# Leaving out the last chunk's update of the running attention state

**Trace summary.** One profiled execution on the slowest core, in us unless ns is written; L12 is line 12 of the kernel. 1 busy time (PEld: TensorE's weight loads), 2 busy tenths in 40 slices (PEclk: granted clock), 3 DMA queues, 4 the chain that ended last, 5 costly groups with the idle time before them and its releaser, 6 DMA issues.

```text
span 359.5 us, 11462 instructions
## 1 busy us (share of the span) xinstructions
PE 337.2 (94%) x4375; PEld 306.9 (85%) x4375; DVE 220.3 (61%) x710; ACT 174.9 (49%) x401; POOL 130.0 (36%) x130
## 2 busy tenths in 40 slices
PE   7999999999999999999999999999989999999910
PEld 6788999888999988889998889999889899999910
DVE  4758985466766546786644568756766554555415
ACT  3885442478344147844414784432345556655600
POOL 4000833210187321017832020645137576455430
PEclk9999999999999999999999999999999999999985
DMA  7963332430001000000100006200556677776129
GB/s 244 303 255 138 145 141 80 177 131 27 9 27 50 17 2 2 0 13 26 44 16 11 0 2 177 77 26 28 162 175 187 176 218 222 191 219 195 35 71 280
DMA packets 32790, 38.67 MB, mean 108 GB/s; under 512 B 4156, under 2 KB 25041, under 8 KB 31713
## 3 DMA queue, kind: packets, MB, share of 16 engines
q1 hardware_dynamic: 26992, 31.76, 28.2%
q0 software_dynamic: 2272, 4.46, 3.6%
q10 hardware_dynamic: 3472, 1.71, 1.6%
HBM read 22.91 MB, written 15.47 MB: 107 GB/s over the span
## 4 chain that ended last, share of the span: by engine, by line
PE 85%; DVE 6%; DMA 4%; issue 2%; ACT 1%; DVEq 1%; SPq 1%; POOLq 0%; POOL 0%; ACTq 0%
PE ps L1212 9%; PE ps L1163 9%; PE ps L1393 9%; PE ps L1409 9%; PE ps L1254 8%; PE ps L1190 8%; PE ps L1219 8%; PE ps L1079 6%; PE ps L1081 6%; PE ps L1080 6%; PE ps L1172 2%; DMA zin<-zbuf 2%; PE ps L1244 2%; DMA ident<-c_ident 1%; PE ps L1380 1%
## 5 line engine op out<-in xcount | busy, mean ns | idle before, releaser
L666 ACT ACTIVATE hT<-ps,b1t 128x128 f32<-128x128 f32 x156 | 44.5, 369 | 36.9 <-PE ps L1393 36.9
L445 POOL TENSOR_TENSOR on<-tcs,rden 128x1024 f32<-128x1024 f32 x16 | 30.4, 1903 | 80.4 <-DVE rden L795 80.4
L487 POOL DMA_INDIRECT ybuf<-yr,slot x32 | 31.7, 992 | 67.4 <-DVE yr L867 32.3
L623 ACT ACTIVATE os<-ps 128x260 f32<-128x260 f32 x64 | 24.8, 388 | 58.6 <-PE ps L1219 58.6
L782 DVE TENSOR_TENSOR state<-ps,state 128x260 f32<-128x260 f32 x64 | 27.3, 427 | 37.9 <-ACT os L623 36.0
L528 POOL DMA_INDIRECT zbuf<-z,tokens x39 | 38.4, 983 | 25.8 <-DVE z L1020 20.4
L1212 PE MATMUL ps<-vcs,am 128*64 128x65 f32 x1024 | 42.2, 225 | 0.0
L1409 PE MATMUL ps<-w_sb,hT 128*128 x312 | 41.7, 277 | 0.3 <-DVE zs L1016 0.2
L1393 PE MATMUL ps<-xb,w1b 128*128 128x128 f32 x312 | 41.9, 278 | 0.0
L772 DVE TENSOR_TENSOR am<-ps,pair 128x1024 f32<-128x1024 f32 x32 | 38.7, 1208 | 3.6 <-PE ps L1163 2.9
L1212 PEld LDWEIGHTS ps<-vcs,am 128*64 128x64 f32 x1024 | 36.8, 137 | 3.9 <-issue 0.2
(11 more groups left out here) (126 smaller groups left out, 568.8 us busy)
## 6 DMA issues: line engine op xcount, KB each, us to landing
w1b<-in_L_ffn_w SPq DMA_DIRECT2D x39, 256.0 KB, 3.1
ybuf<-blank SPq DMA_DIRECT2D x8, 1152.0 KB, 4.7
yb<-ybuf SPq DMA_DIRECT2D x39, 72.0 KB, 2.7
w_sb<-in_L_ffn_w SPq DMA_DIRECT2D x8, 256.0 KB, 4.4
x_sb<-in_L_attn_x SPq DMA_DIRECT2D x4, 256.0 KB, 5.2
pair<-c_pair SPq DMA_DIRECT2D x16, 64.0 KB, 2.3
zin<-zbuf SPq DMA_DIRECT2D x4, 256.0 KB, 4.7
zin<-zbuf ACTq DMA_DIRECT2D x4, 256.0 KB, 5.2
```

The lines of the kernel that those rows point to most:

```text
L445: pool.tensor_tensor(on[:, c % 2, :, :], tcs[:, c % 2, :, 0:DH], rden[:, c % 2, :, None].broadcast_to([P, H, DH]), ALU.mult).then_inc(on_o ...
L487: pool.indirect_dma_start(ybuf, bass.IndirectOffsetOnAxis(ap=slot[:, k, c:c + 1], axis=0), yr[:, k, c, :], None).then_inc(y_out[u], 16)
L666: act.activation(hT[:, b % 2, f, :], ps[:, b % 2 * 2 + f // 2, f % 2 * P:f % 2 * P + P], ACT.Gelu, bias=b1t[:, b % XR, f:f + 1]).then_inc( ...
```

**Starting point.**

- time, median of 3 runs: 362.04 us (361.75 to 362.86)
- profiled execution, its own time: 361.32 us
- its span in the trace: 359.5 us
- TensorE matmuls busy: 337.2 us (94%)
- TensorE weight loads busy (overlapping): 306.9 us (85%)
- VectorE busy: 220.3 us (61%)
- ScalarE busy: 174.9 us (49%)
- GpSimd busy: 130.0 us (36%)
- chain that ended last: PE 85%, DVE 6%, DMA 4%, issue 2%

**Computes.**

```python
def step(carry, inp):                      # over the 2048 tokens
    S_cos, S_sin, z_cos, z_sin = carry
    qc, qs, kc, ks_, v = inp
    S_cos = S_cos + kc[..., :, None] * v[..., None, :]
    S_sin = S_sin + ks_[..., :, None] * v[..., None, :]
    z_cos = z_cos + kc
    z_sin = z_sin + ks_
    num = jnp.einsum('bhi,bhij->bhj', qc, S_cos) + jnp.einsum('bhi,bhij->bhj', qs, S_sin)
    den = jnp.sum(qc * z_cos + qs * z_sin, axis=-1)
    den = jnp.maximum(den, 1e-06)[..., None]
    return ((S_cos, S_sin, z_cos, z_sin), num / den)
...
x = x + attention(layernorm(x))            # step() scanned, then Wo and bo
y = layernorm(x)
top_w, top_idx = jax.lax.top_k(y @ gate_w, 2)
top_w = jax.nn.softmax(top_w, axis=-1)
h = jax.nn.gelu(einsum('td,edf->tef', y, w1) + b1, approximate=False)
out = x + the two chosen experts' (h @ w2 + b2), weighed with top_w
```

**Patch.** For the last chunk of the last unit the state products of `within`, the state additions of `taken`, the turned keys and the sine scaling of the values are left out. The waits that counted them are lowered or left out, and three waits that stood ahead of the last key transposes now stand ahead of a later instruction of the same queue.

```diff
+STATES = NS * GROUPS - NG
+def last_chunk(i, c):
+    return i == NS - 1 and c == SC - 1
...
             def keys(i, c):                      # ScalarE
+                if last_chunk(i, c):
+                    return
                 for r in range(2):
...
             def values_sine(i, m):
+                if last_chunk(i, m // 2):
+                    return
...
                 if n == 0:                       # out_sums
                     act.wait_ge(v_rot, i * V_JOBS + V_JOBS)
-                    act.wait_ge(v_sin, i * V_JOBS + V_JOBS)
+                    act.wait_ge(v_sin, i * V_JOBS + V_JOBS - (2 if i == NS - 1 else 0))
...
                 ob = ps[:, 2 + 2 * (n % 2):4 + 2 * (n % 2), 0:CS]      # taken, VectorE
-                dve.tensor_tensor(state[:, 2 * g:2 * g + 2, :], ps[:, 2 + 2 * (n % 2):4 + 2 * (n % 2), 2 * CS:3 * CS],
-                                  state[:, 2 * g:2 * g + 2, :], ALU.add).then_inc(st_ok, 1)
+                if not last_chunk(i, c):
+                    dve.tensor_tensor(state[:, 2 * g:2 * g + 2, :], ps[:, 2 + 2 * (n % 2):4 + 2 * (n % 2), 2 * CS:3 * CS],
+                                      state[:, 2 * g:2 * g + 2, :], ALU.add).then_inc(st_ok, 1)
...
                 if g == 0:                       # within, TensorE
                     pe.wait_ge(v_rot, i * V_JOBS + 2 * c + 2)
-                    pe.wait_ge(v_sin, i * V_JOBS + 2 * c + 2)
-                    pe.wait_ge(kn_ok, i * K_JOBS + 2 * c + 2)
                     pe.wait_ge(vone, i + 1)
+                    if not last_chunk(i, c):
+                        pe.wait_ge(v_sin, i * V_JOBS + 2 * c + 2)
+                        pe.wait_ge(kn_ok, i * K_JOBS + 2 * c + 2)
                 for q in range(2):
                     for r in range(2):
                         for t in (64, 0):
-                            mm(ps[t:t + 64, 2 + 2 * (n % 2) + r, q * VW:q * VW + VW],
+                            last = mm(ps[t:t + 64, 2 + 2 * (n % 2) + r, q * VW:q * VW + VW],
...
+                if last_chunk(i, c):
+                    last.then_inc(o_ps, 1)
+                    return
                 for q in range(2):
                     for r in (1, 0):
                         last = mm(ps[64 * r:64 * r + 64, 2 + 2 * (n % 2) + q, 2 * CS:3 * CS],
...
                         if p == 5:               # attention, TensorE
                             pe.wait_ge(oT_ok, i * 2 * SC + 2)
-                        if p == 5 and i == NS - 1:
-                            pe.wait_ge(match_ok, 1)
-                            pe.wait_ge(x2_ok, i * SC + 1)
-                        keys(i, KEYS_AT[p])
+                        if not last_chunk(i, KEYS_AT[p]):
+                            keys(i, KEYS_AT[p])
                     if p in TURN_AT:
                         if p < PAIRS:
-                            pe.wait_ge(kn_ok, i * K_JOBS + (6 if p == 4 else 8))
+                            pe.wait_ge(kn_ok, i * K_JOBS + (6 if p == 4 or i == NS - 1 else 8))
                         if p == 6 and i == NS - 1:
                             pe.wait_ge(tab_ok, 1)
+                            pe.wait_ge(match_ok, 1)
...
                     outputs(i, p - 1, opening=not tail and p <= 2)
                     if p == 5 and i == NS - 1:
-                        pe.wait_ge(kn_ok, i * K_JOBS + K_JOBS)
+                        pe.wait_ge(x2_ok, i * SC + 1)
                         block_table(0)
...
-                    pe.wait_ge(st_ok, NS * GROUPS)       # three places
+                    pe.wait_ge(st_ok, STATES)
```

More of the change, by code:

```diff
@@ L1388, in hidden @@
                     pe.wait_ge(tcs_ok, NS * GROUPS)
-                    pe.wait_ge(st_ok, NS * GROUPS)
+                    pe.wait_ge(st_ok, STATES)
                 for f in range(FB):
```

**Effect.** The kernel needs nearly the same time, 0.49% less.

The changed kernel took 360.31 us, median of 22 runs (359.56 to 362.12), against 362.18 us (22 runs, 360.99 to 364.49) for the kernel before: a ratio of 0.9951, 95% interval 0.9936 to 0.9966, or 1.2 to 2.3 us less.

A forecast was written before the change was run, and what follows sets the result against it. TensorE was taken to bound the last attention unit, with a wait for the second load of routed rows; 0.49 us of key transposes plus 0.9 us of the last two groups made 1.4 us, so 360.6 us, between 359.6 and 361.5 us.

The forecast's parts named there:

- The key transposes: One run of sixteen transposes leaves TensorE's queue in the last attention unit: 0.49 us gained, by the last scatter too.
- The state products of the first two groups: Ahead of TensorE's transposes of routed rows: 0.9 us taken out, but turned into a wait for the second load.
- What it was read from: Two row transposes take 0.50 us, two of the same shape 0.22 us: read as TensorE waiting for the second load.
- The products of the last two groups: Behind the transposes of routed rows on TensorE: leaving them out gives 0.9 us, and everything later shifts along.
- The sum: Gain expected for the whole kernel with the wait for the load: 0.49 + 0.9 = 1.4 us, so 360.6 us.
- The gain without the wait: If the second load of routed rows doesn't bind, all work taken from TensorE's queue counts: 2.3 us, 359.7 us.
- the dismissal of the lower clock: Called unlikely: the new wait halves TensorE's pace for some 4 us of matmuls behind it, 364.6 us; slower 0.05.

**Why the prediction was right in its sum, and what it missed.**

The cause of the outcome: the change shortens TensorE's queue by about 2.6 us, and in the changed kernel TensorE gives back about a microsecond of it in a new wait for the second load of routed rows, which the change brings forward by 0.66 us only, little more than the key transposes. With the scatters that this load follows released earlier, and nothing else altered, the changed kernel took 358.40 us instead of 360.31 us, and the wait of 0.97 us was gone from its trace.

1. The key transposes were put at 0.49 us, which the scatter and so the load would gain too. Between the projections on either side of them TensorE needed 11.17 us before and 10.62 us after, 0.55 us less. From the first of these projections to the issue of the second load it was 17.23 us before and 16.57 us after, 0.66 us less. The step holds. That the load gained no more is in part chance: the scatter's path to the first load was 0.59 us shorter in the changed kernel's trace, and SyncE's issue of a weight load between the two loads took 0.84 us instead of 0.36 us.
2. The state products of the first two groups, 0.9 us, were to be lost in a wait of about a microsecond. The trace shows 0.97 us of idle TensorE, ended by the load. With only these products and their additions left out nothing was gained (363.47 us, ratio 1.0033, TensorE waiting 1.43 us); with the load made early enough the same omission brought the ratio to 0.9959, where the early load alone has 0.9984. The step holds, and this is its test in both directions. What it was read from holds only in part: the kernel before's two row transposes take 0.50 us on the chain and two others 0.22 us, and the 0.28 us between them was taken for a wait for the load. With the load made early in the kernel before, 0.13 us of it went, and 0.15 us stayed for a reason that is open.
3. The products of the last two groups were put at 0.9 us. The stretch that holds them went from 1.97 to 1.08 us, 0.89 us less. The step holds.
4. The sum was 1.4 us. The trace has 1.54 us at the projection behind the last group, and 0.3 us more from 286 us on, ahead of a bias copy of VectorE, which the prediction did not have and whose cause stays open. The measured 1.87 us (1.2 to 2.3) contains both.
5. The gain without the wait was put at 2.3 us, by TensorE's own work alone, as VectorE was said to wait for TensorE here. It is 2.60 us in the traces with the load in time on both sides: 0.54 us at the key transposes, 0.89 and 0.90 us at the two pairs of groups, and 0.26 us in the stretch from the turned outputs to the row transposes, which shrinks from 2.06 to 1.80 us. That last term was left at zero, and it is VectorE's: with the old work in place, the weight loads of the last state-times-query products wait 0.32 us for VectorE's output sums. Without the state addition (0.43 us) ahead of them these sums are taken sooner, and the wait is gone. (The medians of the same two kernels differ by 3.4 us; the rest is open.)
6. The step that did not hold is the dismissal of the lower clock (a slower kernel was given a chance of 0.05), from one row in which eight matmuls kept their pace behind 0.80 us of idle. That row says nothing of longer waits. With the last scatter released one state addition later TensorE waited 2.00 us, and behind it the granted clock was 0.64 and 0.51 for some 4 us, 1.2 GHz for most of it; that cost 1.57 us, where the prediction had put 4 us. It isn't the usual case in the changed kernel: its profiled execution keeps a granted clock of 1.00 behind the wait, and 3 of 22 executions have a mean granted clock under 0.979; they took 361.6 to 362.1 us. That those three met the same fall there is read from their mean clocks, as they have no trace. The slowest of all, 362.12 us, has a mean clock of 0.984, so a late execution needs no lower clock.

The Trainium skill, page "TensorE: Matmul & The Clock Gate", section "What's actually happening", states that the array runs either at half or at full rate, by how busy it has lately been; the traces agree in that the stretch behind the 2.00 us wait settles at 0.51 and returns to 1.00.

The wait is also a likely reason, not a shown one, why the medians gain more from the earlier scatters (1.9 us) than the one traced pair does (1.19 us). The profiled execution of the changed kernel was its quickest, with a scatter that landed in 2.27 us, and that of the kernel with the earlier scatters was the slowest of its five; in two other traces the same scatter took 2.83 and 3.27 us. In the kernel before a late landing is partly hidden behind the products that the change leaves out, and in the changed kernel all of it is waited for. How often the landing is late could not be seen, as only one execution of a kernel has a trace. The clock has little share in the median of the changed kernel: without its three executions of a low mean clock it is 360.22 us instead of 360.31 us. It has more where only the first two groups' work was left out: there the seven executions with a mean clock of 0.980 or more have a median of 362.20 us, as the kernel before (362.28 us), and the five with less took 363.26 to 365.33 us. So that kernel was slower than the kernel before mainly through these five; that the wait brought their clock down is likely from the counts, and has no trace.

**What to carry to other kernels.**

Work taken from the queue of the busiest engine is worth its length only up to the next place where that queue waits for something that did not become quicker: look there first, and price the two sides of that place apart. Here moving the release of a scatter some 4 us ahead was worth as much as the change itself, though the same move alone, with the old work still in front of the wait, measured 0.16% (0 to 0.3%). And a wait opened in a stream of matmuls may cost more than its length, so a row with a shorter idle stretch doesn't clear a longer one.

**What the runs showed of the hardware that was not expected.**

- The same scatter of 128 rows took 2.27, 2.83 and 3.27 us from its issue to the wait that it ended in three traces, and a load of a block of rows 2.10 to 2.76 us. The Trainium skill, page "DMA: Bandwidth & Descriptors", section "Anatomy of one DMA — SWDGE (gpsimd) path", puts a fixed cost of about 2 us on a transfer that GpSimd issues, as it does this scatter, most of it for the confirmed landing; the quickest trace agrees, with 2.27 us, and the slowest has 1 us more.
- Behind an idle stretch of 2.00 us TensorE's granted clock stayed at 1.00 for the first 0.8 us of new work (255.71 to 256.50 us), then fell to 0.50, 1.2 GHz, and was back at 1.00 from 260 us on; behind 0.97 and 1.43 us, in the traces of two other kernels, it stayed at 2.4 GHz.
